# A batched matrix product on eight cores: the last batch's result is laid out and stored block by block

## The edit

The tile `result` and the slab of `out` for the last batch hold the four blocks one after the other, 512 values (2 KB) of each partition in one piece. The four blocks are written and stored in the same order, by the same engines, with the same sizes. A block that was stored as 256 pieces of 1 KB is now 128 pieces of 2 KB; each of the last two stores has 128 pieces of 1 KB, as before. On the host, `kernel()` puts the blocks of the last batch in their places.

```diff
-        result = t_in[0]
+        result = {(i, j): t_in[0][:, 2 * i + j].rearrange("p (m n) -> p m n", m=BLOCK)
+                  for i in range(2) for j in range(2)}
+        stored = {(i, j): out[LAST, :, 2 * i + j].rearrange("p (m n) -> p m n", m=BLOCK)
+                  for i in range(2) for j in range(2)}
...
-            sp.dma_start(out[LAST, :, corner[0], half[0]], result[:, corner[0], half[0]])._wait_ge(
+            sp.dma_start(stored[0, 0], result[0, 0])._wait_ge(
                 c11_ready, 1).then_inc(y_stored, 16)
-            sp.dma_start(out[LAST, :, corner[1], half[1]], result[:, corner[1], half[1]])._wait_ge(
+            sp.dma_start(stored[1, 1], result[1, 1])._wait_ge(
                 c22_ready, 1).then_inc(y_stored, 16)
-            sp.dma_start(out[LAST, :, corner[0], half[1]], result[:, corner[0], half[1]])._wait_ge(
+            sp.dma_start(stored[0, 1], result[0, 1])._wait_ge(
                 c12_ready, 1).then_inc(y_stored, 16)
-            sp.dma_start(out[LAST, :, BLOCK, half[0]], result[:, BLOCK, half[0]])._wait_ge(
+            sp.dma_start(stored[1, 0][:, 0], result[1, 0][:, 0])._wait_ge(
                 c21_ready, 1).then_inc(y_stored, 16)
...
-            nc.scalar.copy(result[:, corner[0], half[0]], bank(0))._wait_ge(block_product_ready, 5).then_inc(c11_ready, 1)
-            act.dma_start(out[LAST, :, TILES - 1, half[0]], result[:, TILES - 1, half[0]])._wait_ge(
+            nc.scalar.copy(result[0, 0], bank(0))._wait_ge(block_product_ready, 5).then_inc(c11_ready, 1)
+            act.dma_start(stored[1, 0][:, 1], result[1, 0][:, 1])._wait_ge(
                 c21_ready, 2).then_inc(y_stored, 16)
...
-            nc.vector.tensor_tensor(result[:, corner[1], half[1]], bank(2), product_124[:], ALU.add)._wait_ge(
+            nc.vector.tensor_tensor(result[1, 1], bank(2), product_124[:], ALU.add)._wait_ge(
                 product_124_ready, 1).then_inc(c22_ready, 1)
-            nc.vector.tensor_tensor(result[:, corner[0], half[1]], bank(1), product_1[:], ALU.add)._wait_ge(
+            nc.vector.tensor_tensor(result[0, 1], bank(1), product_1[:], ALU.add)._wait_ge(
                 block_product_ready, 6).then_inc(c12_ready, 1)
             for m in range(BLOCK):
-                nc.vector.tensor_tensor(result[:, BLOCK + m, half[0]], bank(2)[:, m], product_12[:, m], ALU.add)._wait_ge(
+                nc.vector.tensor_tensor(result[1, 0][:, m], bank(2)[:, m], product_12[:, m], ALU.add)._wait_ge(
                     block_product_ready, 7 + m).then_inc(c21_ready, 1)
...
+        blocks = mine[LAST].reshape(P, 2, 2, BLOCK, HALF)
+        mine[LAST] = blocks.transpose(0, 1, 3, 2, 4).reshape(P, TILES, N)
```

More of the change, by code:

```diff
@@ L482 @@
     res = run_bass_kernel_spmd(build_program(), in_maps, core_ids=list(range(NCORES)))
-    return np.concatenate([res.results[core]["out"].reshape(BC, D, N) for core in range(NCORES)])
+    y = []
+    for core in range(NCORES):
+        mine = np.array(res.results[core]["out"]).reshape(BC, P, TILES, N)
+        blocks = mine[LAST].reshape(P, 2, 2, BLOCK, HALF)
+        mine[LAST] = blocks.transpose(0, 1, 3, 2, 4).reshape(P, TILES, N)
+        y.append(mine.reshape(BC, D, N))
+    return np.concatenate(y)
```

## The computation

```python
def reference(x, itok, T):            # x: 32 x 512 x 512 f32, T: 100 x 512 x 512 f32
    Tb = T[itok - 1]                  # one 512 x 512 matrix for each batch
    return x + einsum('bij,bjk->bik', Tb, x)
```

## Where the time went without the edit

| | |
|---|---|
| three runs | 59.41, 59.76, 63.05 us; median 59.76 us |
| the profiled execution's own time | 59.35 us |
| its span, slowest core (core 0) | 57.8 us |
| spans, cores 0 to 7 | 57.8, 56.5, 57.4, 57.0, 56.6, 57.0, 56.8, 56.0 us |
| mean granted TensorE clock, lowest of the cores | 0.994 |
| PE busy, core 0 | 50.2 us (87%) |
| DVE, ACT, POOL busy, core 0 | 37.6, 27.4, 8.0 us |
| DMA on core 0 | 12.64 MB in 3428 packets, mean 219 GB/s |
| chain that ended last | PE 71%, DMA 16%, the rest 2% and less each |
| stores of the last batch, issue to landing | 3 of 256 KB, median 3.0 us; 2 of 128 KB, 2.5 and 2.4 us |

### One profiled run, no edit

The page is one execution under the profiler, slowest core; times in us unless marked ns, Lnnn a source line. Parts: engine busy times, 40 slices in busy tenths (PEclk is TensorE's granted clock), DMA queues, the critical chain, the costliest instruction groups (busy, mean ns, idle before and its releaser), DMA issues.

```text
span 57.8 us, 770 instructions; the slowest of 8 cores (56.0 to 57.8 us)
## 1 busy us (share of the span) xinstructions
PE 50.2 (87%) x246; PEld 39.2 (68%) x246; DVE 37.6 (65%) x73; ACT 27.4 (47%) x51; POOL 8.0 (14%) x14
## 2 busy tenths in 40 slices
PE   0999933966999999999999999999999999999700
PEld 0334403835888888888888778888886999998600
DVE  1030064206292379699905999999999999999510
ACT  2700164017460292860003999965999996030000
POOL 2027777773000000000000000000000000000000
PEclk9999999999999999999999999999999999999998
DMA  0294777999999999999998995059200000883593
GB/s 0 13 65 173 238 133 167 284 241 326 301 295 275 315 354 360 318 289 318 306 363 346 391 437 227 17 221 414 91 0 0 0 0 0 363 357 116 167 345 121
DMA packets 3428, 12.64 MB, mean 219 GB/s; under 512 B 480, under 2 KB 1504, under 8 KB 2528
## 3 DMA queue, kind: packets, MB, share of 16 engines
q1 hardware_dynamic: 2400, 8.26, 42.5%
q0 software_dynamic: 880, 4.19, 24.6%
q10 hardware_dynamic: 144, 0.13, 0.7%
HBM read 8.39 MB, written 4.19 MB: 218 GB/s over the span
## 4 chain that ended last, share of the span: by engine, by line
PE 71%; DMA 16%; POOL 2%; issue 2%; DVE 2%; ACT 1%
PE y_sum L234 18%; PE y_sum L238 17%; PE y_sum L242 17%; DMA t_in<-table,index 13%; PE y_sum L264 7%; PE y_sum L268 6%; PE y_sum L266 6%; DMA token<-tokens 4%; POOL t_in L184 2%; ACT t_high L285 1%; DVE t_in L462 1%; DVE index L401 0%; DVE bounded L398 0%; DVE wrap L400 0%
## 5 line engine op out<-in xcount | busy, mean ns | idle before, releaser
L234 PE MATMUL y_sum<-x_high,t_high 128*128 128x512 f32 x44 | 12.0, 393 | 1.0 <-ACT t_high L285 1.0
L365 DVE TENSOR_TENSOR t_low<-t_in,t_high 128x512 fp32r<-128x512 f32 x12 | 8.3, 689 | 5.8 <-ACT t_high L285 3.9
L238 PE MATMUL y_sum<-x_high,t_low 128*128 128x512 f32 x44 | 11.8, 390 | 0.0
L242 PE MATMUL y_sum<-x_low,t_high 128*128 128x512 f32 x44 | 11.8, 389 | 0.0
L359 DVE TENSOR_TENSOR x_low<-x_in,x_high 128x512 fp32r<-128x512 f32 x12 | 8.2, 687 | 4.0 <-ACT x_high L279 4.0
L234 PEld LDWEIGHTS y_sum<-x_high,t_high 128*128 128x128 f32 x44 | 8.1, 188 | 3.3 <-issue 1.7
L302 ACT CAST t_high<-t_in 128x512 fp32r<-128x512 f32 x8 | 5.0, 620 | 10.1 <-DVE t_in L371 10.1
L279 ACT CAST x_high<-x_in 128x512 fp32r<-128x512 f32 x12 | 7.3, 616 | 4.5 <-DMA x_in<-x 4.5
L238 PEld LDWEIGHTS y_sum<-x_high,t_low 128*128 128x128 f32 x44 | 8.3, 188 | 1.8
L242 PEld LDWEIGHTS y_sum<-x_low,t_high 128*128 128x128 f32 x44 | 8.3, 188 | 1.7
L264 PE MATMUL y_sum<-x_high,t_low 128*128 128x256 f32 x28 | 8.1, 288 | 0.2
(11 more groups left out here) (43 smaller groups left out, 41.9 us busy)
## 6 DMA issues: line engine op xcount, KB each, us to landing
out<-x_in SPq DMA_DIRECT2D x3, 1024.0 KB, 4.5
x_in<-x SPq DMA_DIRECT2D x4, 512.0 KB, 8.6
x_in<-x SPq DMA_DIRECT2D x2, 1024.0 KB, 18.2
out<-t_in SPq DMA_DIRECT2D x3, 256.0 KB, 3.0
out<-t_in SPq DMA_DIRECT2D x1, 128.0 KB, 2.5
out<-t_in ACTq DMA_DIRECT2D x1, 128.0 KB, 2.4
t_in<-table,index POOLq DMA_INDIRECT x7, 11.6
token<-tokens SPq DMA_DIRECT2D x1, 2.0 KB, 2.1
```

Of the source, the lines that this page charges most:

```text
L234: nc.tensor.matmul(tile(b, m), t_high[s][:, c, columns(m)], x_high[s][:, c], start=(c == 0), stop=False)
L238: nc.tensor.matmul(tile(b, m), t_low[s][:, c, columns(m)], x_high[s][:, c], start=False, stop=False)
L242: last = nc.tensor.matmul(tile(b, m), t_high[s][:, c, columns(m)], x_low[s][:, c], start=False, stop=(c == TILES - 1))
L365: nc.vector.tensor_tensor(t_low[s][:, c], t_in[b][:, c], t_high[s][:, c].bitcast(F32), ALU.subtract)._wait_ge(t_high_ready, b * TILES + c ...
```

## A guess before measuring

The prediction took the last store's chain plus data queued at 340 GB/s as the bound; the 2.1 us floor left core 0 at most 0.6 us, others 0.1 to 0.3, slowest core about 0.35: 59.2 us, range 58.7 to 59.8 us.

## Timing with the edit

Slower: a run takes 1.2% more time than it did.

| | before | after |
|---|---|---|
| median of the runs | 59.52 us (5 runs) | 60.22 us (5 runs, 60.18 to 60.39) |
| ratio, 95% interval | | 1.012 [1.008, 1.016] |
| profiled execution's own time | 59.35 us | 60.21 us |
| span of the slowest core | 57.8 us (core 0) | 58.6 us (core 6) |
| mean span of the 8 cores | 56.9 us | 57.8 us |

The kernel is 1.2% slower. Some executions take some per cent longer, such as one of 63.05 us before the change (others of that length had cores at a granted clock of 0.84 to 0.86), and the ratios, with their intervals, leave those out.

What follows compares the result with a forecast made beforehand.

Steps and rivals of the forecast that it cites:

- a chain of matmul, add, issue and landing: End of the last batch, each core: last matmul, DVE add of 0.42 us, issue of a 128 KB store, landing.
- the data of three blocks: Core 0 before the change: three blocks of 256 KB keep the DMA engines the limit from 54.3 to 56.8 us.
- Bytes stay the same: Three stores of the last batch: pieces go from 256 of 1 KB to 128 of 2 KB, with bytes unchanged.
- the floor of a store alone: Last store, issue to end: 0.8 us to first data, 0.4 us of data, 0.9 us to the end, 2.1 us.
- the backlog: Queued store data on core 0: second store's data starts some 0.5 us sooner, so none remains when the last store comes.
- The named way to be slower: Long issue not due to piece count hits a later store, 0.8 us on the chain: 60.4 us; no separate chance given.
- The long second issue: Second store of the last batch, core 0: issue falls from 1.17 us to about 0.4 us with 128 pieces.
- the benefit that the prediction summed: End of the last batch: core 0 saves at most 0.6 us, the others 0.1 to 0.3 us.

## Looking back

### Why the prediction was wrong

**The main cause.** The change was forecast to save 0.35 us, 59.2 us in all, and cost 0.7 us: 60.22 us, 1.012 [1.008, 1.016] of before, outside the range of 58.7 to 59.8 us. It stayed within 2%, which had been given a chance of 0.93, but on the other side. The cause is the pattern of HBM addresses that the stores of the last batch now write together: each block 2 KB out of every 8 KB, in place of twice 1 KB in two different 2 KB rows. With it the DMA engines, as busy as before, move mostly 130 to 300 GB/s instead of 340 on core 0 from the second block on, and the time from the last store's issue to the end grows from 2.4 to 3.3 us, mean of 8 cores. With the same 2 KB pieces laid dense in HBM it is 2.15 us; with the new SBUF layout alone, stored to the old places, 2.4 us; with the new places in HBM alone, in pieces of 1 KB, 3.4 us. Nor is it that the stores start closer together: a core with dense blocks that issued its five stores at the same distances as core 0 of the changed kernel needed 2.0 us where that one needed 3.6 us. That the slow element is a set of HBM banks or channels is only argued: no run shows how HBM divides its addresses.

**The bound was seen rightly.** The prediction held that a chain of matmul, add, issue and landing sets the end, and that on top of it the data of three blocks queues at 340 GB/s. So it is: SP's last wait on core 5, for the stores to land, was 2.5 us before and 3.9 us after. This made the rate of the writes the term that counts.

**"Bytes stay the same", and so does their rate: here it failed.** The prediction reckoned with 340 GB/s or the floor of a store alone, and treated new addresses as free. It counted pieces and bytes and never asked which addresses are in flight at once. The 786 KB that took 2.3 us at 340 GB/s take 3.5 us at 225, near the mean of the slow stretch on core 0. That is an estimate of 1.2 us more; the cores lost 0.9 us on average behind the last issue, and on core 0 the queued data began earlier, at about 53.1 us instead of 54.5. So the backlog, which the prediction had gone when the last store comes, stayed: the engines of core 0 were busy without a break from the first block to the end.

**The named way to be slower came near by luck.** It put 0.8 us on the chain through a long issue that hits a later store, 60.4 us in all. The time, 60.22 us, is near, but no later issue was long (at most 0.44 us for the third, 0.33 us for the fourth, 0.38 us for the last on core 0), and the last store was issued at 54.5 us on average in both kernels. A fall of the writing rate was not named among the ways to be wrong.

**The long second issue would shrink to 0.4 us, for it has fewer pieces: wrong in its reason.** The issue took 0.63 to 1.17 us on the eight cores before, mean 0.76, and 0.33 to 0.87 after, mean 0.62. But with dense blocks, also 128 pieces, it took 0.33 to 1.15 us, mean 0.75, and with 256 pieces, the SBUF side alone, 0.38 us on core 0. What half the pieces do give is seen in the first issue, 0.39 us with 256 pieces and 0.33 us with 128 on every core. Something else sets most of the second; it was not followed further, as it isn't what made the kernel slower.

**The floor of 2.1 us from the last issue to the end: right in size.** With dense blocks the cores needed 2.0 to 2.5 us, mean 2.15. So the benefit that the prediction summed, 0.1 to 0.3 us on most cores, does exist in the traces (2.4 to 2.15 us), but only with the blocks dense; whether the larger pieces or the dense addresses bring it was not separated. In the times it is too small to be told from nothing (0.999 [0.990, 1.008]), in the mean span of the cores it is 0.4 us.

**DVE and ACT, and the matmuls: rightly left out.** The last add takes 0.42 us in both, and the last store is issued at 54.5 us on average in both.

The Trainium skill, "DMA: Bandwidth & Descriptors", section "Latency and other measured facts", warns of HBM row pitches at large powers of two: there the rate of copies falls as the pitch of the per-partition rows grows, it is put down to channel aliasing as an inference, and the advice is to pad the pitch or to lay tiles out contiguously. Its rows are 512 KiB and more apart; the traces here agree in kind at a pitch of 4 and 8 KB, for small stores of 2 KB pieces (2.7 and 3.3 us against 2.15 us dense), and the advice to lay out contiguously held. The pitch alone does not decide here: before the change the pitch was 8 KB too, with two pieces of 1 KB in each, and the writes flowed near 340 GB/s. Still, the warning would have put the loss among the rivals.

### What to carry to other kernels

Longer pieces are no gain by themselves. When a change moves the addresses of stores that are in flight together, price the rate as well as the number of pieces: here it fell by about a third with the DMA engines as busy as ever. Where a layout in HBM is yours to choose because the host can undo it, lay out densely what is stored together; that was the fastest form here on the average core, and in the time not measurably slower than before. Read the DMA share and the GB/s together. For a change at the end of a kernel, the time from the last issue to the end of each core, over all cores, shows what the time of the slowest core hides; one execution scatters, so set the mean span of the cores over the runs beside it.

### What the runs showed of the hardware

- The rate of writes depends on addresses at a scale of a few KB. A packet of SP's queue took on core 5 46 ns before (55.7% x 16 engines x 5 us / 960 packets) and 46 ns with only the place in SBUF changed, 67 ns with 1 KB pieces at the new addresses, 123 ns with 2 KB pieces there, and 68 ns with 2 KB pieces dense.
- A store alone is not slowed: with its address pattern changed as the others' the first block still flowed at 383 to 396 GB/s on core 0. The rate falls once the second block's stores are under way.
- The slowdown differs between cores, and goes by neighbours. After the change, cores 0 to 7 needed 3.6, 3.4, 3.2, 3.3, 3.9, 3.8, 2.9 and 2.8 us from the last issue to the end: cores 0 and 1, 2 and 3, 4 and 5, 6 and 7 lie within 0.2 us of each other, and no other way to pair the eight gives smaller differences. With a pitch of 4 KB it is much the same (3.0 and 3.1, 2.5 and 2.3, 2.5 and 2.2, 2.9 and 3.0 us); with the new places in HBM alone cores 2 and 3 differ by 0.7 us. This fits a slow element that two neighbouring cores share, but does not show it. The Trainium skill, "HBM Reference", section "Specifications (TRN2)", has two cores share one HBM domain, at about 358 GB/s for each; the 340 GB/s of the undisturbed stretches lies just under it, though single slices reach 442. Whether the slow writes need the other core of such a pair was not tried, and stays open.
